# The causal mask moved to VectorE, an expert tile's units moved up, and the gathered rows summed by three engines

### What does this kernel compute?

```python
xn = layernorm(x)
# attention, one "unit" for each of 16 heads and 2 sequences
logits = (xn @ w_q + b_q) @ (xn @ w_k + b_k).T / sqrt(128)
logits = logits - 1e10 * (1 - mask)          # mask: query >= key
attn = (softmax(logits) @ (xn @ w_v + b_v)) @ w_o + b_o
# experts
shared = (silu(xn @ sg.T) * (xn @ su.T)) @ sd.T * sigmoid(xn @ shared_gate.T)
weights, sel = top_k(softmax(xn @ gate_w.T), 4)
sparse = sum(weights[:, j] * expert[sel[:, j]](xn) for j in range(4))
out = x + attn + shared + sparse
```

### Which lines change?

VectorE adds the mask to the diagonal blocks of the scores in PSUM; the three matmuls of TensorE that did it in each unit are gone. In the steps with expert tiles, ScalarE's tanh of the second tile goes ahead of a weight copy, and VectorE's units of that tile go ahead of the low parts of the attention weights. The gathered rows are weighted by ScalarE, summed in pairs by GpSimd, and the sum is added to `acc` by VectorE with one addition a token group; the combination comes one step later than before for most groups, and the last two groups are gathered in one step.

```diff
@@ -45,10 +45,11 @@
 FIRST_STEP = 2
 
 SETS = 4
-FETCHED_AT = {25: (0, 1), 26: (2, 3), 27: (4,), 28: (5,), 29: (6,), 30: (7,)}
+FETCHED_AT = {25: (0, 1), 26: (2, 3), 27: (4,), 28: (5,), 29: (6, 7)}
+
+WEIGHTED_AT = {u + 1: ts for u, ts in FETCHED_AT.items()}
+COMBINED_AT = {u + 2: ts for u, ts in FETCHED_AT.items()}
 MIXED_END = 25
-
-COMBINED_AT = {26: (0, 1), 27: (2, 3), 28: (4,), 29: (5,), 30: (6,), 31: (7,)}
 ZERO_PARTS = 16
 WARM_UP = 12
 ROUND = 1.5 * 2 ** 23
@@ -120,9 +121,7 @@
 
 def combined_before(u):
 
-    if not isinstance(u, int):
-        return 0
-    return sum(len(ts) for step, ts in COMBINED_AT.items() if step < u) + (1 if u in COMBINED_AT else 0)
+    return sum(len(ts) for step, ts in COMBINED_AT.items() if step <= u) if isinstance(u, int) else 0
 
 
 def in_mixed(u):
@@ -530,12 +530,21 @@
 
             def fetch(t):
 
+                if t >= SETS:
+                    pool.wait_ge(combined, t - SETS + 1)
                 for j in range(TOPK):
-                    if t >= SETS:
-                        pool.wait_ge(combined, TOPK * (t - SETS) + j + 1)
                     pool.indirect_dma_start(
                         out=got[:, t % SETS, j, :], out_offset=None, in_=y_slots[:, :],
                         in_offset=bass.IndirectOffsetOnAxis(ap=slot[:, j, t:t + 1], axis=0)).then_inc(fetched[t % SETS], 16)
+
+            def sum_rows(t):
+
+                rows = got[:, t % SETS]
+                pool.wait_ge(weighted, t + 1)
+                pool.tensor_tensor(rows[:, 0, :], rows[:, 0, :], rows[:, 1, :], ALU.add)
+                pool.tensor_tensor(rows[:, 2, :], rows[:, 2, :], rows[:, 3, :], ALU.add).then_inc(summed, 1)
+                pool.wait_ge(summed, 2 * t + 1)
+                pool.tensor_tensor(rows[:, 0, :], rows[:, 0, :], rows[:, 2, :], ALU.add).then_inc(summed, 1)
 
             def step(u, j, n):
                 s = 4 * (j - FIRST_STEP)
@@ -558,6 +567,8 @@
                         pool.wait_ge(y_st[k], 16 * ((TILES - 1 - 2 * k) // RING + 1))
                 for t in FETCHED_AT.get(u, ()):
                     fetch(t)
+                for t in WEIGHTED_AT.get(u, ()):
+                    sum_rows(t)
 
             for u in range(UNITS + 1):
                 step(u, u % 4, u // 4)
@@ -679,12 +690,10 @@
                         continue
                     if due(u) and in_mixed(u - 1):
                         pe.wait_ge(a_pt, 3 * (u - 1) + 1 + bank)
-                    three(banks[S_BANKS[bank]][:, at:at + keys], lambda a: qT_r[:, a, q * P:(q + 1) * P],
-                          lambda a: kT_r[:, a, 0:keys], first=q != 1, last=False)
-                    blocks = (0, 2, 1, 1)[q]
-                    if blocks:
-                        pe.matmul(banks[S_BANKS[bank]][:, at + q * P:at + (q + blocks) * P], identb[:, :],
-                                  maskb[:, None, :].to_broadcast([P, blocks, P]), start=False, stop=True).then_inc(a_s, 1)
+                    ins = three(banks[S_BANKS[bank]][:, at:at + keys], lambda a: qT_r[:, a, q * P:(q + 1) * P],
+                                lambda a: kT_r[:, a, 0:keys], first=q != 1, last=q != 0)
+                    if q:
+                        ins.then_inc(a_s, 1)
 
             def transposes(u, m):
 
@@ -993,6 +1002,13 @@
                 act.wait_ge(a_out, 2 * (UNITS - 1))
                 act.activation(oT_r[:, HI, g * 2 * P:(g + 1) * 2 * P], banks[S_BANKS[g]][:, 0:2 * P], ACT.Copy).then_inc(last_oth, 1)
 
+            def weight_rows(t):
+                act.wait_ge(fetched[t % SETS], 16 * TOPK * (t // SETS + 1))
+                for j in range(TOPK):
+                    rows = got[:, t % SETS, j, :]
+                    ins = act.activation(rows, rows, ACT.Identity, scale=top[:, t, j:j + 1])
+                ins.then_inc(weighted, 1)
+
             def tanh(n, s):
                 i = tile_of(n, s)
                 if exists(i, TILES):
@@ -1067,8 +1083,8 @@
                 if now:
                     weights_high(u, 1)
                     weights_high(u, 2)
+                tanh(n, s + 1)
                 up_high(n, s + 4)
-                tanh(n, s + 1)
                 result(n, s)
                 down_high(n, s + 3)
                 hidden_high(n, s + 1)
@@ -1079,6 +1095,9 @@
                 down_high(n, s + 4)
                 hidden_high(n, s + 2)
                 tokens_high(n, s + 4)
+                if isinstance(u, int):
+                    for t in WEIGHTED_AT.get(u, ()):
+                        weight_rows(t)
                 if not in_mixed(u) and exists(u + 2, UNITS):
                     values_high(u + 2, 1 - j // 2, j % 2, G0)
                 if following:
@@ -1293,9 +1312,18 @@
                                          op0=ALU.add, op1=ALU.subtract).then_inc(done, 1)
 
             def largest_scores(u, b, of):
+
+                for q, bank, at, _ in SCORES[1:]:
+                    if q in of:
+                        blocks = 2 if q == 1 else 1
+                        dve.wait_ge(a_s, 3 * u + 1 + bank)
+                        diagonal = banks[S_BANKS[bank]][:, at + q * P:at + (q + blocks) * P].rearrange(
+                            "p (r n) -> p r n", r=blocks)
+                        dve.tensor_tensor(diagonal, diagonal, maskb[:, None, :].to_broadcast([P, blocks, P]),
+                                          ALU.add).then_inc(a_masked, 1)
                 for q, bank, at, _ in SCORES:
                     if q in of:
-                        dve.wait_ge(a_s, 3 * u + 1 + bank)
+                        dve.wait_ge(a_masked, 3 * u + 1 + bank)
                         ins = dve.tensor_reduce(nmax[:, b, q:q + 1], banks[S_BANKS[bank]][:, at:at + (q + 1) * P],
                                                 AX.X, ALU.max, negate=True)
                 if of[-1] == QT - 1:
@@ -1346,7 +1374,7 @@
                     else:
                         dve.wait_ge(bias_add, TT)
                     if combined_before(u + 1):
-                        dve.wait_ge(combined, TOPK * combined_before(u + 1))
+                        dve.wait_ge(combined, combined_before(u + 1))
                 dve.wait_ge(a_out, 2 * u + 1 + g)
                 for m in range(2):
                     q = 2 * g + m
@@ -1356,16 +1384,12 @@
                                                    op0=ALU.mult, op1=ALU.add)
                 ins.then_inc(a_acc, 1)
 
-            def combine(t, units):
+            def combine(ts, units):
 
                 dve.wait_ge(a_acc, 2 * units)
-                for j in range(TOPK):
-                    if j:
-                        dve.wait_ge(combined, TOPK * t + j)
-                    else:
-                        dve.wait_ge(fetched[t % SETS], 16 * TOPK * (t // SETS + 1))
-                    dve.scalar_tensor_tensor(out=acc[:, t, :], in0=got[:, t % SETS, j, :], scalar=top[:, t, j:j + 1], in1=acc[:, t, :],
-                                             op0=ALU.mult, op1=ALU.add).then_inc(combined, 1)
+                for t in ts:
+                    dve.wait_ge(summed, 2 * t + 2)
+                    dve.tensor_tensor(acc[:, t, :], acc[:, t, :], got[:, t % SETS, 0, :], ALU.add).then_inc(combined, 1)
 
             def hidden(n, s):
 
@@ -1408,7 +1432,7 @@
                 if following:
                     low_with_bias(u + 1, j1, 0)
                 if isinstance(u, int) and u in COMBINED_AT:
-                    combine(COMBINED_AT[u][0], u - 1)
+                    combine(COMBINED_AT[u], u - 1)
                 hidden(n, s)
                 if following:
                     low_with_bias(u + 1, j1, 1)
@@ -1419,11 +1443,12 @@
                     weights_low(u, 0)
                 hidden_low(n, s)
                 tokens_low(n, s + 2)
+                if in_mixed(u):
+                    hidden(n, s + 1)
                 if now:
                     weights_low(u, 1)
                     weights_low(u, 2)
                     one_over_sums(u, j)
-                hidden(n, s + 1)
                 if before and not is_last(u):
                     add_output(u - 1, j0, 0)
                     add_output(u - 1, j0, 1)
@@ -1447,9 +1472,6 @@
                     attended(u)
                 hidden_low(n, s + 3)
                 tokens_low(n, s + 5)
-                if isinstance(u, int):
-                    for t in COMBINED_AT.get(u, ())[1:]:
-                        combine(t, u)
 
             shared_hidden(0)
             softmax()
```

More of the change, by code:

```diff
@@ L301, in layer_kernel @@
                                     "uph", "up", "dnh", "dn"))
-        combined = sem("combined")
+        combined, weighted, summed = sem("combined"), sem("weighted"), sem("summed")
         a_q, a_k, a_v, a_qh, a_kh, a_vh, a_qs, a_ks, a_vs = (
@@ L307, in layer_kernel @@
             sem("a_" + n) for n in ("s", "mx", "max", "exp", "tp", "pth", "pt", "pv", "oth", "ot"))
+        a_masked = sem("a_masked")
         a_rs, a_out, a_acc, pad_rdy = sem("a_rs"), sem("a_out"), sem("a_acc"), sem("pad_rdy")
@@ L413, in _ @@
```

(2 more changed lines are left out.)

### Where does the old version spend its time?

How to read it: one execution, slowest core, us unless ns; L and a number is a source line. 1 busy time by engine, 2 the same in 40 slices (tenths; PEclk the granted TensorE clock), 3 DMA queues, 4 the chain that set the end, 5 groups by cost and what they waited for, 6 DMA issues and landing times.

```text
span 659.9 us, 14086 instructions
## 1 busy us (share of the span) xinstructions
PE 617.2 (94%) x4104; PEld 553.7 (84%) x4104; DVE 480.3 (73%) x1206; ACT 423.1 (64%) x1054; POOL 426.8 (65%) x463
## 2 busy tenths in 40 slices
PE   7699887999999999999999999999999999988895
PEld 4478776899999998999999899999999999877774
DVE  6359666577787777778777777777787877678885
ACT  3532334677777877777787777788777776444432
POOL 3570576886669766687767866787766874386500
PEclk9989999799999999999999999999999999989998
DMA  4799942667665676666666666556666402322201
GB/s 171 224 360 342 337 162 100 222 202 216 195 210 171 190 217 196 188 206 192 190 204 187 194 204 209 184 170 210 204 197 203 141 17 66 97 79 73 57 21 52
DMA packets 77630, 116.46 MB, mean 176 GB/s; under 512 B 6856, under 2 KB 48776, under 8 KB 77576
## 3 DMA queue, kind: packets, MB, share of 16 engines
q1 hardware_dynamic: 74504, 107.42, 51.9%
q0 software_dynamic: 3072, 8.39, 4.0%
HBM read 86.69 MB, written 29.10 MB: 175 GB/s over the span
## 4 chain that ended last, share of the span: by engine, by line
PE 60%; DVE 13%; SPq 9%; issue 5%; POOL 5%; ACT 4%; DMA 2%; DVEq 0%; ACTq 0%
PE bank L569 49%; DVE probT_r L1316 5%; SPq L357 5%; POOL x_slots L507 5%; PE bank L805 3%; SPq L325 2%; DVE acc L1367 2%; PE bank L795 2%; ACT probT_r L984 2%; DMA x_slots<-zeros 2%; DVE hT_r L1394 1%; PE bank L702 1%; PE bank L796 1%; PE bank L785 1%; PE bank L784 1%
## 5 line engine op out<-in xcount | busy, mean ns | idle before, releaser
L519 POOL TENSOR_TENSOR wup_r<-wup,wup_r 128x704 fp32r<-128x704 f32 x91 | 155.0, 1703 | 88.7 <-ACT wup_r L1030 88.7
L569 PE MATMUL bank<-wup_r,xT_r 128*128 128x352 f32 x546 | 106.2, 330 | 0.0
L569 PE MATMUL bank<-xnT_r,wqk_r 128*128 128x512 f32 x384 | 102.7, 403 | 3.6 <-DVE v_r L1309 1.5
L569 PEld LDWEIGHTS bank<-wup_r,xT_r 128*128 128x128 f32 x546 | 88.0, 189 | 2.1
L569 PEld LDWEIGHTS bank<-xnT_r,wqk_r 128*128 128x128 f32 x384 | 68.6, 188 | 18.8 <-issue 5.8
L526 POOL TENSOR_TENSOR wdn_lo<-wdn,wdn_r 128x256 fp32r<-128x256 f32 x91 | 67.3, 739 | 26.0 <-ACT wdn_r L1038 23.2
L569 PE MATMUL bank<-kT_r,qT_r 128*128 128x256 f32 (+2 forms) x384 | 80.2, 337 | 1.2 <-DVE probT_r L1316 1.2
L965 ACT ACTIVATE prob<-bank,nmaxs 128x128 f32<-128x128 f32 (+3 forms) x128 | 66.6, 525 | 15.7 <-DVE nmaxs L1304 15.3
L1030 ACT ACTIVATE wup_r<-wup 128x704 fp32r<-128x704 f32 x91 | 72.7, 799 | 4.3 <-issue 4.3
L569 PE MATMUL bank<-probT_r,v_r 128*128 128x256 f32 (+2 forms) x390 | 72.6, 326 | 1.4 <-DVE probT_r L1316 1.4
L529 POOL TENSOR_TENSOR wdn_r<-wdn,wdn_r 64x256 fp32r<-64x256 f32 x91 | 66.7, 732 | 0.0
(11 more groups left out here) (159 smaller groups left out, 1375.7 us busy)
## 6 DMA issues: line engine op xcount, KB each, us to landing
wup<-w_up SPq DMA_DIRECT2D x91, 352.0 KB, 3.4
wdn<-w_down SPq DMA_DIRECT2D x91, 256.0 KB, 3.3
x_t<-x_slots SPq DMA_DIRECT2D x45, 256.0 KB, 2.8
y_slots<-y_sb SPq DMA_DIRECT2D x45, 256.0 KB, 2.6
x_slots<-zeros SPq DMA_DIRECT2D x11, 768.0 KB, 8.0
wqk_in<-w_qk SPq DMA_DIRECT2D x16, 257.0 KB, 3.3
x_slots<-zeros SPq DMA_DIRECT2D x5, 640.0 KB, 8.1
wv_in<-w_v SPq DMA_DIRECT2D x8, 256.0 KB, 3.7
```

Source lines behind the costliest of these rows:

```text
L519: pool.tensor_tensor(wup_r[:, LO, s % SPLITS, :], wup[:, s % RING, :], value(wup_r[:, HI, s % SPLITS, :]), ALU.subtract).then_inc(e_up, 1)
L569: ins = pe.matmul(out_, stationary(a), moving(b), start=first and m == 0, stop=last and m == 2)
```

### How fast was the old version?

| What | us |
|---|---|
| time, median of 3 runs | 660.39 (659.01 to 660.54) |
| the profiled execution: own time, span | 661.69, 659.9 |
| busy in the span: TensorE, VectorE, ScalarE, GpSimd | 617.2, 480.3, 423.1, 426.8 |
| busy from 300 to 400 us: TensorE, VectorE, ScalarE, GpSimd | 98.2, 75.3, 76.6, 73.5 |
| busy from 600 to 620 us: TensorE, VectorE, ScalarE, GpSimd | 17.5, 17.4, 6.9, 9.4 |
| one step with expert tiles, by the chain of waits (530.58 to 549.89) | 19.3 |
| VectorE, one 128x256 subtraction from PSUM (mean) | 0.42 |
| the same engine's 128x128 product of two operands, one in PSUM (mean) | 0.28 |
| ScalarE, one 128x256 copy (mean) | 0.385 |
| GpSimd, one 128x256 subtraction (mean) | 0.74 |

### What happened to the run time?

The edit hardly moved the run time (+0.36%).

The changed kernel takes 662.35 us (median of 16 runs, 660.21 to 665.3) against 660.49 us for the kernel before (16 runs beside them). The ratio is 1.0036, with a 95% interval of 1.0024 to 1.0048: slower by about 2 us, where 18 us less was forecast.

A forecast was written before the change was run, and what follows sets the result against it. TensorE was taken as the limit mid-span, with VectorE and TensorE taking turns behind about 570 us. The terms summed as 660 - 11 - 3 - 7 + 3 = 642 us, between 632 and 654, with chance 0.85 of faster.

The forecast's parts named there:

- Removing the mask products: TensorE, every unit: three mask products fewer save 0.35 us a unit, 11 us over 32 units, nearly all on the path.
- VectorE carrying the masks: VectorE's PSUM adds, 0.42 and twice 0.27 us, about 1 us a unit; share rises from 75 to some 80%, which it can carry.
- The way to a slower kernel that the prediction itself named: Masks in VectorE's order between expert-tile units hold up TensorE 1 us in each of 25 mixed steps: about 667 us; slower 0.09.
- The moved tanh and units: Second expert tile: going ahead cuts TensorE's 6.5 us wait for hid; 3 us counted, since VectorE may idle for the tanh.
- The new combination: Last steps: four weighted additions a tile become one of about 0.42 us; some 12 us leave VectorE, perhaps 7 us show.
- The longer way from scores to exponentials: The mask lengthens this way, 1 us in the last unit and some in the steps before: a loss of 3 us.

### Why the change came out slower

**Main cause.** The mask on VectorE costs more than TensorE's products did. With the mask put back on TensorE alone the kernel takes 648.81 us; with VectorE's additions it takes 662.35, 13.5 us more. Without any mask it takes 645.99, so the products that were saved were worth 2.8 us, which the spread of the runs does not tell from nothing, and the additions that replaced them cost 16.4. In 22 steps with expert tiles TensorE stood idle for 13.85 us with VectorE's additions, for 3.4 without any mask, and for 0.02 with the mask on TensorE.

**Removing the mask products, forecast at 11 us "nearly all on the path": the step that failed.** Their price on TensorE was read nearly rightly (from the place of the product of 256 columns to the next scores, 1.09 us in the kernel before, it took 0.97 after, 0.12 less where 0.14 was forecast). But that a product costs TensorE's time does not make it worth that time. In the kernel before, TensorE was busy for 98.2 of 100 us, but in the step looked at VectorE was only half a microsecond ahead of it at one place: VectorE had the third expert tile's units (`hid`, which TensorE transposes) ready at 329.69 us, and TensorE came to them at 330.23. What TensorE saves beyond 0.5 us a step, it waits for there, and the moved units use up most of it: with them and the mask on TensorE 0.16 us were left (341.76 to 341.92).

The Trainium skill, "Perfetto Trace Analysis", section "Identifying the Most-Contended Engine", says that the busy time of matmuls is not a good measure of how close a kernel comes to TensorE's limit, and goes by the rate of floating-point operations and the busy share of weight loads instead. In this case the two busy times differ: from 300 to 400 us the weight loads were busy for 91.2 us before and 90.6 after, the matmuls for 98.2 and 96.5. No run here shows which of them is nearer to the limit.

**VectorE carrying the masks, forecast as free since its share would only rise to some 80%: wrong.** The prices were near (0.42 us for 256 columns and 0.29 for 128, forecast 0.42 and 0.27), and the share came out as forecast (78 of 100 us from 300 to 400). The share was the wrong question. VectorE works its list in order, and in the stretch ahead of the third tile it had next to no idle time (0.18 us before, none after). The mask addition of 256 columns took 0.45 us of that stretch; with it the third tile's transposes began 1.39 us after the scores ahead of them (347.26 to 348.65), without any mask 0.92 (341.26 to 342.18). In the whole run TensorE waited 14.1 us for `hid`, where it had waited 6.5. The way to a slower kernel that the prediction itself named, masks in order between the units holding up TensorE in each step, is the one that happened, at about 0.5 us a step and not 1, and in 23 steps and not 25, since the 91 tiles, four a step, end there.

**The moved tanh and units, forecast at 3 us: right in mechanism, too small.** With the mask on TensorE they are worth 7.8 us (656.60 with the new combination alone, 648.81 with both): the second tile's wait goes and a step with tiles falls from 19.43 to 19.02 us. The prediction went by the idle time, 6.5 us in all, and a wait cost more than that: the second tile's transposes began 1.31 us after the products ahead of them where TensorE stood idle 0.43 us (324.64 to 325.95 in the kernel before), and 0.72 where it did not (343.31 to 344.03 in the changed one). That is 0.59 us for 0.43, as without a wait the next matmuls begin before the modelled end of the last ones (344.03 against 343.31 + 0.89 = 344.20). With the mask on VectorE the gain is lost at the third tile: the two parts draw on the same half microsecond. The mask on VectorE costs 3.1 us where nothing else is changed (662.67 against 659.56) and 13.5 us where the units have been moved and the combination is new; 10.2 of these lie in 22 steps with tiles, in which the new combination alone changes nothing (19.43 us a step against 19.42).

**The new combination, forecast at 7 us: 3.0 measured.** It takes 12.2 us off VectorE (32 x 0.485 less 8 x 0.418), but TensorE's waits that VectorE's weighted additions made came to 6.2 us in all, in five steps (1.8, 1.6, 1.6, 0.6 and 0.6). They went, and in one step VectorE now waits for sums that GpSimd starts only after eight gathers, which shows as a single wait of 3.9 us on TensorE. The prediction had no term for that wait.

**The longer way from scores to exponentials, forecast at 3 us: 3.5 in the last seven steps.** In the last unit VectorE goes from the reciprocals to the end of the scaling of the maxima in 5.14 us (638.12 to 643.26) with the masks and in 3.65 us (625.37 to 629.02) with the mask on TensorE. Of these 1.49 us the additions make 1.14; the rest is the scaling itself, which took 0.66 us instead of 0.31 beside a sum of GpSimd (see below). So the size is near the forecast in part by chance. The idle time of TensorE behind it grows by the same 1.49 us, from 2.55 to 4.04. TensorE's timeline of the changed kernel:

```profile
639.98 2.18 PE L580 MATMUL bank<-probT_r,v_r 128*128 128x512 f32 x12 [0.34 <-DVE acc L1382]
646.19 2.93 PE L580 MATMUL bank<-wo_r,oT_r 128*128 128x256 f32 x12 [4.04 <-DVE oT_r L1361]
```

and of the kernel with the mask back on TensorE:

```profile
627.23 2.17 PE L579 MATMUL bank<-probT_r,v_r 128*128 128x512 f32 x12
631.95 1.83 PE L579 MATMUL bank<-wo_r,oT_r 128*128 128x256 f32 x12 [2.55 <-DVE oT_r L1353]
```

**What stays open.** The steps with tiles differ by 0.3 to 0.6 us within one trace, each kernel's are read from one trace, and the medians come from different rounds (the kernel before took 660.49, 659.56 and 659.46 us in them), so a microsecond of these sums is not resolved. What the moved tanh and the moved units are worth one without the other was not tried. Whether the mask could pay on VectorE with the values' high part ahead of the exponentials, so that the fourth tile does not wait either, was not tried.

### What carries over to other kernels?

Before work is moved off an engine that is busy all the time, look in the trace how far ahead of it the engine that feeds it is at each handover: that distance (here 0.5 us a step) is about all that the move can bring while the feeding engine keeps its own order and work, and all parts of a change share it. An engine's share of busy time says nothing of a stretch in which it works without a gap; place added work by the order of its list, and after moving it look for the next wait on the same way. Measure the parts of a combined change one by one: here one part hid gains of 3.0 and 7.8 us in the other two.

### What did the runs show of the hardware?

A small operation of VectorE was held up by GpSimd. The scaling of the four maxima, 128x4 in SBUF, took 0.17 us in most units of the changed kernel; in the last it took 0.66 us and ended at 643.26, just behind a sum of GpSimd that ended at 643.23. VectorE's and GpSimd's timelines of the changed kernel:

```profile
642.60 0.66 DVE L1332 TENSOR_SCALAR nmaxs<-nmax 128x4 f32<-128x4 f32 x1
```

```profile
642.51 0.72 POOL L547 TENSOR_TENSOR got<-got 128x256 f32<-128x256 f32 x1
```

In the kernel without a mask the same operation lasted from 343.22 to 343.89 beside a subtraction of GpSimd that ended at 343.86, and its median over the 32 units was 0.59 us. In the kernel before it took 0.25 or 0.26 us in 22 of the 32 units, and ended 0.02 to 0.04 us behind a subtraction of GpSimd in each of them. So work moved to GpSimd can lengthen VectorE's way even where the two share no data. The Trainium skill, "SBUF — State Buffer", section "Who interferes with whom", describes a pair of SBUF ports that VectorE and GpSimd share, held by one instruction to its end, and names this kind of operation among those that can take it; these times agree with that.

TensorE's granted clock fell behind the idle time of the last unit: in the changed kernel, after 4.04 us without work, it was 0.51 of full speed from 646 to 648 us, the level of 1.2 GHz, and 0.63 from 648 to 650, and the twelve output products took 2.93 us, against 1.83 in the kernel with the mask on TensorE. There it fell behind those products: it was 0.50 from 634 to 642 us, and the last 18 products with the values took 4.21 us, against 3.66 in the changed kernel. It fell in the last unit of the kernel before as well (0.50 from 648 to 650 us, behind 2.41 us without work and some 2 us of matmuls), so it is no cause of the difference that these runs can single out. The stretches of the changed kernel (start:end, width, then busy time and count of TensorE, weight loads, VectorE, ScalarE and GpSimd, clock, DMA share, GB/s):

```profile
644.00:646.00 2.00, 0.00 (x0) 0.00 (x0) 0.55 (x1) 1.99 (x7) 0.00 (x0) 1.00 0.00 0
646.00:648.00 2.00, 1.81 (x8) 1.81 (x9) 0.83 (x4) 0.00 (x0) 0.00 (x0) 0.51 0.00 0
648.00:650.00 2.00, 2.00 (x14) 2.00 (x13) 1.69 (x4) 0.12 (x1) 0.00 (x0) 0.63 0.00 0
```
